# Sixteen resident tiles of token rows instead of eight in the expert stage of an attention and mixture-of-experts kernel

## The chip, the cores and the metric

The kernel runs on one core of a Trainium2 chip. The metric is the device time of one execution in microseconds (us), lower is better. The engines are named as in the profile: PE is TensorE's matmuls and PEld its weight loads, DVE is VectorE, ACT is ScalarE, POOL is GpSimd, SP is SyncE, which here issues most DMAs. A "q" behind an engine's name (PEldq, SPq) means its sequencer: register, branch, wait and DMA-issuing instructions.

## What is computed

One transformer layer over x of shape 8 x 512 x 128 (4096 tokens), all in float32: layer norm, attention with 8 query heads over one shared key and value head, residual, then a second layer norm and a mixture of 9 experts of which each token takes its best two:

```
x = x + attention(layernorm(x))
logits = layernorm(x) @ Wr                       # 9 experts
w, idx = top_k(softmax(logits), 2); w = w / sum(w)
for each expert e that a token chose:
    x_token += w_e * ((silu(h @ Wg[e]) * (h @ Wu[e])) @ Wd[e])      # h = layernorm(x), 128 -> 352 -> 128
```

## The kernel before

**Attention.** The eight batches of 512 tokens are worked off one after the other, with a loop whose body holds two batches on PE, ACT and DVE (batches 1 to 6) and one on POOL. While batch b is in attention, the tokens of an earlier batch get their experts: DVE counts each token's place in its expert's list, and POOL scatters the rows (128 values, the row number of the result, and the weight: 130 words) to a list in HBM, `xs_dram`, with indirect DMAs (`dispatch`, line 401, eight per batch).

**Expert stage.** The lists are cut into 72 tiles of 128 rows (`TILES`); a tile belongs to one expert. The number of each tile's first row and expert are computed at run time on DVE and read into registers from the tables `row_tab` (by SP, line 345) and `e_tab` (by PE, line 793). A tile passes through the engines so:

1. SP loads its rows from `xs_dram` (`load_tile`, line 349, DMA on line 352).
2. PE transposes them (line 801). ACT and DVE copy the transpose out of PSUM in two parts (lines 994 and 1372).
3. PE forms the gate and the up product (three matmuls each, lines 524, 525, 528); ACT applies silu (line 999), DVE multiplies (line 1362).
4. PE transposes the hidden rows (line 816), DVE copies them (line 1368), PE multiplies by Wd (line 827).
5. ACT scales the result with the row's weight and writes it to `ys` (`m_result`, line 1001), and POOL scatters it to `y_dram` by the row numbers in the loaded rows (`results`, line 495, DMA on line 499).

PE works these in a fixed order. In the slot of tile i it does: the transpose of tile i+1, the gate and up products of tile i, the transpose of the hidden rows of tile i-1, and the down product of tile i-2. The down product of tile j is the last work in the slot of tile j+2, so ACT makes its result as PE begins the slot of tile j+3.

**Groups.** `NX` is 8. The token rows `xs` and the results `ys` have eight places each, with one semaphore per place for the loads (`xs_in`) and one for the scatters (`y_out`). The nine groups of eight tiles are all alike, `expert_group(g, first, last)`: groups 0, 1 and the last (8) are written out, groups 2 to 7 are the turns of a loop on each engine (POOL's loop holds groups 2 to 8; SP's loop groups 3 to 8). The load of a tile waits until the scatter of the tile eight back has landed, since it goes to the same place of `xs`, and because of that alone ACT can write `ys` with no wait of its own.

Every four tiles PE loads four expert numbers into registers (line 838), and at the first tile of each group, between the gate and the up product, once more the two of the last tiles of the group before (line 843):

```
                    if i % 4 == 0:
                        e = (list(e) if i else []) + list(experts(g * NX + i, 4))
                    if not (last and i == NX - 1):
                        m_transpose(*tile(g, i + 1))
                    m_product(g, i, e[i], False)
                    if i == 0 and not first:
                        old = experts(g * NX - 2, 2)
```

**What runs beside groups 0 and 1.** The last batch's tokens are still being placed. DVE does this between tiles (lines 1386 to 1409): in group 1 it finishes their places (`place`, tile 9), sets `dve_tab` to 2 (line 1399), and computes the tables of the other 48 tiles, after which `dve_tab` is 3 (line 1238, tile 14). PE waits for 3 ahead of group 2 (line 870). POOL puts the last batch's eight dispatch DMAs between the results of group 1, two ahead of each of the results of tiles 11 to 14 (line 512). The first 24 tiles (`EARLY`) come from rows that are in HBM already. SP's order is:

```
            load_group(0)
            load_group(1)

            sp.wait_ge(dve_tab, 2)
            for n in range(0, E, 3):
                ...
                    sp.dma_start(xs_dram[bass.ds(ends[i], 128), :], padrows[:, n + i, :]).then_inc(fill_out, 16)
            load_group(2)
```

The nine DMAs of the loop write rows of padding behind each expert's list (line 369). Then SP waits for the tables, the padding and all dispatches (`xs_out`, line 374) and goes into its loop. At the end it waits for the last scatter into each place (line 379), loads the results (line 382), DVE adds them to x, and SP stores x.

Of the kernel before, what the change touches and what calls it, by code (L numbers as in the profile page):

```python
# [48 lines left out]
ROW = D + 2  # L49
# [8 lines left out]
GROUPS = TILES // NX  # L58
# [56 lines left out]
def block_kernel(nc, x, wq, bq, wkv, bkv, wo, wr, wg, wu, wd, consts, dest, positions, out):  # L115
    ctx = ExitStack()
    with ctx:
# [115 lines left out]
        xs, = carve(wgu_in[:, :, :].rearrange("p a n -> p (a n)"), [(NX, ROW)])  # L233
# [59 lines left out]
        xs_in = [sem(f"xs_in{i}") for i in range(NX)]  # L293
        y_out = [sem(f"y_out{i}") for i in range(NX)]
# [18 lines left out]
        def _(sp):  # L313
# [35 lines left out]
            def load_tile(g, i, row):  # L349
                if not (isinstance(g, int) and g == 0):  # L350
                    sp.wait_ge(y_out[i], g * 16)
                sp.dma_start(xs[:, i, :], xs_dram[bass.ds(row, 128), :]).then_inc(xs_in[i], 16)

            def load_group(g):
                rows = []
                for i in range(0, NX, 4):
                    rows += table_entries(row_tab, g * NX + i, 4, XS_ROWS - 128)
                for i in range(NX):
                    load_tile(g, i, rows[i])

            sp.wait_ge(rows_free, B - 1)
            load_group(0)
            load_group(1)
# [6 lines left out]
            load_group(2)  # L370
# [4 lines left out]
            with sp.Fori(EARLY // NX, GROUPS) as g:  # L375
                load_group(g)

            for i in range(NX):
                sp.wait_ge(y_out[i], 16 * GROUPS)
# [12 lines left out]
        def _(pool):  # L392
# [102 lines left out]
            def results(g, i):  # L495
                pool.wait_ge(m_ys, g * NX + i + 1)
                if not isinstance(g, int):
                    passed(pool)
                pool.indirect_dma_start(  # L499
                    y_dram[:, :], bass.IndirectOffsetOnAxis(ap=xs[:, i, D:D + 1].bitcast(I32), axis=0),  # L500
                    ys[:, i, :], None).then_inc(y_out[i], 16)

            for i in range(NX):
                if i == 6:

                    pool.wait_ge(dve_gap, B)
                    pool.tensor_tensor(e2[:, :], euler[:, :], gap[:, :], ALU.pow).then_inc(pool_e2, 1)
                results(0, i)

            for i in range(NX):  # L510
                if 3 <= i < 3 + SCATTERS // 2:
                    dispatch(B - 1, 2 * (i - 3), 2 * (i - 3) + 2)
                results(1, i)
            with pool.Fori(2, GROUPS) as g:
                for i in range(NX):
                    results(g, i)

        @block.tensor
        def _(pe):  # L520
# [276 lines left out]
            def m_transpose(g, i):  # L797
                pe.wait_ge(xs_in[i], g * 16 + 16)
                if not (isinstance(g, int) and g * NX + i == 0):
                    pe.wait_ge(m_xTl, g * NX + i)  # L800
                pe.transpose(bank[0][:, 0:D], xs[:, i, 0:D], ident).then_inc(m_xT, 1)

            def m_product(g, i, e, up):
                if not up:
                    pe.wait_ge(m_xTl, g * NX + i + 1)
                at = e * (2 * I) + (I if up else 0)
                pairs(bank[(4 if up else 2) + i % 2][:, 0:I], [x[:, i % 2, :] for x in xsT],
                      [w[:, bass.ds(at, I)] for w in wgu_flat]).then_inc(m_u if up else m_g, 1)

            def m_hidden_t(g, i):  # L810
                j = g * NX + i
                pe.wait_ge(m_hid, j + 1)
                if not (isinstance(g, int) and j < 1):
                    pe.wait_ge(m_hTc, j)
                for c in range(IC):
                    last = pe.transpose(bank[6][:, c * 128:(c + 1) * 128],  # L816
                                        hid[:, i % 2, c * 128:(c + 1) * 128], ident)
                last.then_inc(m_hT, 1)

            def m_down(g, i, e, last_tile=False):  # L820
                j = g * NX + i
                if last_tile:
                    pe.wait_ge(m_hTc, j + 1)
                if not (isinstance(g, int) and j < 1):
                    pe.wait_ge(m_ys, j)
                for c in range(IC):
                    last = pe.matmul(bank[7][:, 0:D], hidT[:, i % 2, c * 128:(c + 1) * 128],  # L827
                                     wd_flat[:, bass.ds(e * (IC * D) + c * D, D)], start=(c == 0),
                                     stop=(c == IC - 1))
                last.then_inc(m_y, 1)  # L830

            def tile(g, i):
                return (g + i // NX, i % NX)

            def expert_group(g, first, last):
                for i in range(NX):
                    if i % 4 == 0:
                        e = (list(e) if i else []) + list(experts(g * NX + i, 4))
                    if not (last and i == NX - 1):
                        m_transpose(*tile(g, i + 1))  # L840
                    m_product(g, i, e[i], False)
                    if i == 0 and not first:
                        old = experts(g * NX - 2, 2)
                    if first and i == 1:
                        pe.wait_ge(act_oT, B)
                    m_product(g, i, e[i], True)
                    if not (first and i == 0):
                        m_hidden_t(*tile(g, i - 1))
                    if not (first and i < 2):
                        m_down(*tile(g, i - 2), old[i] if i < 2 else e[i - 2])  # L850
                    if isinstance(g, int):
                        if (g, i) == (0, 0):
                            residual(B - 1, False)
                        elif (g, i) == (0, 4):
                            normed(B - 1, False)
                        elif (g, i) == (0, 5):
                            logits(B - 1, False)
                        elif (g, i) == (1, 1):
                            ranks(B - 1, False)
# [15 lines left out]
            m_hidden_t(GROUPS - 1, NX - 1)  # L875
            m_down(GROUPS - 1, NX - 2, old[0])
            m_down(GROUPS - 1, NX - 1, old[1], last_tile=True)

        @block.scalar  # L880
        def _(act):
# [109 lines left out]
            def m_rows(g, i):  # L991
                j = g * NX + i
                act.wait_ge(m_xT, j + 1)
                act.copy(xsT[0][:, i % 2, :], bank[0][:, 0:D]).then_inc(m_xTc, 1)

            def m_silu(g, i):
                j = g * NX + i
# [3 lines left out]
            def m_result(g, i):  # L1001
                j = g * NX + i

                act.wait_ge(m_y, j + 1)
                act.activation(ys[:, i, :], bank[7][:, 0:D], ACT.Copy,  # L1005
                               scale=xs[:, i, D + 1:D + 2]).then_inc(m_ys, 1)

            def tile(g, i):
                return (g + i // NX, i % NX)

            def expert_group(g, first, last):
                for i in range(NX):
                    if not (last and i == NX - 1):
# [11 lines left out]
            expert_group(0, True, False)  # L1025
            expert_group(1, False, False)
            with act.Fori(2, GROUPS - 1) as g:
                expert_group(g, False, False)
            expert_group(GROUPS - 1, False, True)
            m_result(GROUPS - 1, NX - 2)  # L1030
            m_result(GROUPS - 1, NX - 1)
# [3 lines left out]
        def _(dve):  # L1035
# [322 lines left out]
            def m_hidden(g, i):  # L1358
                j = g * NX + i
# [5 lines left out]
            def m_hidden_t(g, i):  # L1365
                j = g * NX + i
# [3 lines left out]
            def m_rows_rest(g, i):  # L1370
                dve.wait_ge(m_xTc, g * NX + i + 1)
# [3 lines left out]
            def tile(g, i):  # L1375
                return (g + i // NX, i % NX)

            def expert_group(g, first, last):
                for i in range(NX):
                    if not (last and i == NX - 1):  # L1380
# [5 lines left out]
                    if isinstance(g, int):  # L1386
# [10 lines left out]
                        elif (g, i) == (1, 1):  # L1397
                            place(B - 1)
                            dve.tensor_copy(fill_i[:, :], fill[:, :]).then_inc(dve_tab, 1)
                        elif (g, i) == (1, 2):  # L1400
                            expert_tiles(False)
                        elif (g, i) == (1, 3):
                            late_rise()
                        elif (g, i) == (1, 4):
                            tile_experts(TILES - EARLY)
                        elif (g, i) == (1, 5):
                            tile_skips(False, TILES - EARLY)
                        elif (g, i) == (1, 6):
# [5 lines left out]
            expert_group(0, True, False)  # L1414
            expert_group(1, False, False)
            with dve.Fori(2, GROUPS - 1) as g:
                expert_group(g, False, False)
            expert_group(GROUPS - 1, False, True)
            m_hidden_t(GROUPS - 1, NX - 1)
# [31 lines left out]
```

## Time and profile before

| | |
|---|---|
| median of three runs | 658.05 us (657.57 to 658.83) |
| the profiled execution | 658.56 us |
| its span in the trace | 656.7 us |
| PE busy in the span | 600.8 us (91%) |
| expert stage, from PE's first tile transpose to its last down product | 467.4 to about 632.7 us |
| results loaded, added and stored | 634 to 657 us |

The page of the profile gives busy time by engine, the span in 40 slices, the DMA queues, the chain of work that ended last, and the costliest groups of instructions. The timeline of one engine lists instructions in order of time; in brackets stands how long the engine had been idle before and what ended that. "issue" there is time in which the engine waited for nothing that the profile shows. Times are microseconds from the start of the span.

### The profile page before, as it was taken

The page shows a single profiled execution, that of the slowest core. Times are in us where ns is not written, and L with a number is a line of the kernel's source. Part 1 is how long each engine was busy: PE and PEld are TensorE (multiplying, and loading weights), DVE is VectorE, ACT ScalarE, POOL GpSimd, SP SyncE. Part 2 cuts the span into 40 slices and gives each one's busy share as a digit, 9 for nine tenths or more (in the row PEclk, how much of TensorE's full clock was granted, in tenths as well). Part 3 has the DMA queues.
Part 4 walks back from the last instruction along what each step waited for, and adds up shares of the span by engine and source line. Part 5 has one row for each costly group of instructions (what it writes and reads, how often), then busy time and mean ns, then how long its engine had stood idle before and what let it go on. Part 6 is the DMA issues. An engine that isn't in the chain of part 4 may idle for free.

```text
span 656.7 us, 13818 instructions
## 1 busy us (share of the span) xinstructions
PE 600.8 (91%) x3787; PEld 520.1 (79%) x3788; DVE 453.4 (69%) x1432; ACT 400.2 (61%) x1095; POOL 413.8 (63%) x503
## 2 busy tenths in 40 slices
PE   8899899999989999998999999999998999999940
PEld 6688788778768877876787787788797999999940
DVE  5768676876867687686768768787578555655626
ACT  3777676677577667756766775767544444444420
POOL 4998964696478469647846974775555644435430
PEclk9999999999999999999999999999999999999985
DMA  9221400000000000000000000001013222222229
GB/s 271 77 68 45 121 1 1 10 26 1 2 22 13 0 9 25 0 2 22 13 0 9 25 0 1 21 24 24 28 55 102 74 60 62 59 60 60 66 90 321
DMA packets 34856, 30.74 MB, mean 47 GB/s; under 512 B 4880, under 2 KB 31216, under 8 KB 34800
## 3 DMA queue, kind: packets, MB, share of 16 engines
q1 hardware_dynamic: 30160, 20.51, 11.2%
q0 software_dynamic: 4352, 8.99, 4.1%
q10 hardware_dynamic: 288, 0.66, 0.3%
q8 instruction: 16, 0.26, 0.2%
q14 instruction: 40, 0.33, 0.2%
HBM read 17.93 MB, written 12.21 MB: 46 GB/s over the span
## 4 chain that ended last, share of the span: by engine, by line
PE 50%; POOL 21%; DVE 12%; issue 10%; DMA 3%; ACT 3%; POOLq 0%; SPq 0%; DVEq 0%; ACTq 0%
POOL xs_dram L407 9%; PE bank L524 8%; PE bank L528 7%; PE bank L525 7%; PE bank L632 6%; PE bank L827 6%; POOL pr L429 5%; PE bank L653 3%; PE bank L816 3%; POOL qT L422 2%; POOL qT L420 2%; PE bank L657 2%; DVE pr L1110 1%; DVE qT_in L1098 1%; PE bank L649 1%
## 5 line engine op out<-in xcount | busy, mean ns | idle before, releaser
L912 ACT ACTIVATE pr<-pr,nmax 128x128 f32<-128x128 f32 (+3 forms) x256 | 141.8, 555 | 100.9 <-DVE nmax L1110 100.3
L429 POOL TENSOR_TENSOR pr<-pr,rinv 128x128 f32<-128x128 f32 (+2 forms) x192 | 115.4, 631 | 44.6 <-DVE rinv L1117 44.1
L499 POOL DMA_INDIRECT y_dram<-pr,wgu_in x72 | 69.1, 960 | 76.4 <-ACT pr L1005 71.4
L1110 DVE CUSTOM_DVE_ANT_0 pr<-bank,cst 128x128 f32<-128x128 f32 (+3 forms) x256 | 114.0, 487 | 4.1 <-PE bank L528 1.0
L632 PEld LDWEIGHTS bank<-cst,pr 128*128 128x128 f32 x640 | 75.5, 141 | 41.6 <-POOL pr L429 12.7
L632 PE MATMUL bank<-cst,pr 128*128 128x128 f32 x640 | 91.7, 275 | 10.3 <-POOL pr L429 7.7
L1098 DVE SCALAR_TENSOR_TENSOR qT_in<-bank,bq_sb,pe_sb 128x512 f32<-128x512 f32 x64 | 47.9, 749 | 61.5 <-PE bank L528 54.7
L422 POOL TENSOR_TENSOR qT<-qT_in,qT 128x512 fp32r<-128x512 f32 x64 | 82.1, 1283 | 5.2
L420 POOL CAST qT<-qT_in 128x512 fp32r<-128x512 f32 x64 | 39.8, 621 | 71.1 <-DVE qT_in L1098 70.2
L407 POOL DMA_INDIRECT xs_dram<-payload,slot x64 | 63.8, 997 | 17.7 <-issue 15.0
L1005 ACT ACTIVATE pr<-bank,wgu_in 128x128 f32<-128x128 f32 x72 | 26.5, 368 | 77.2 <-PE bank L827 77.2
L926 ACT COPY pT<-bank 128x384 f32<-128x384 f32 x128 | 59.5, 480 | 19.4 <-PE bank L632 19.2
L524 PE MATMUL bank<-kT,qT 128*128 128x256 f32 (+2 forms) x192 | 69.9, 364 | 0.8 <-POOL qT L422 0.8
L525 PE MATMUL bank<-kT,qT 128*128 128x256 f32 (+2 forms) x192 | 64.9, 338 | 0.0
L528 PE MATMUL bank<-kT,qT 128*128 128x256 f32 (+2 forms) x192 | 64.7, 337 | 0.0
L827 PE MATMUL bank<-wd_sb,pr 128*128 x432 | 60.1, 275 | 0.7 <-ACT pr L1005 0.7
L524 PE MATMUL bank<-wgu_sb,xsT 128*128 x144 | 53.6, 372 | 1.8 <-issue 1.8
L827 PEld LDWEIGHTS bank<-wd_sb,pr 128*128 128x128 f32 x432 | 53.9, 192 | 0.9 <-issue 0.8
L1362 DVE TENSOR_TENSOR pr<-pT,bank 128x352 f32<-128x352 f32 x72 | 37.4, 520 | 23.6 <-ACT pT L999 17.6
L919 ACT ACTIVATE pr<-pr,rinv 128x512 f32<-128x512 f32 x64 | 46.5, 727 | 8.5 <-DVE rinv L1117 8.5
L653 PE MATMUL bank<-pT,vw 128*128 128x384 f32 x128 | 51.6, 485 | 0.0
L1121 DVE TENSOR_TENSOR pTl<-bank,pTh 128x512 fp32r<-128x512 f32 x64 | 43.5, 680 | 10.5 <-ACT pTh L926 10.0
(177 smaller groups left out, 1488.8 us busy)
## 6 DMA issues: line engine op xcount, KB each, us to landing
wgu_in<-xs_dram SPq DMA_DIRECT2D x72, 65.0 KB, 1.9
x_all<-L_attn_x SPq DMA_DIRECT2D x8, 256.0 KB, 5.4
out<-x_all SPq DMA_DIRECT2D x8, 256.0 KB, 6.0
wgu_in<-L_ffn_Wg SPq DMA_DIRECT2D x9, 176.0 KB, 2.3
wgu_in<-L_ffn_Wu SPq DMA_DIRECT2D x9, 176.0 KB, 2.6
wd_sb<-L_ffn_Wd SPq DMA_DIRECT2D x2, 576.0 KB, 6.3
y_dram<-pr,wgu_in POOLq DMA_INDIRECT x72
xs_dram<-payload,slot POOLq DMA_INDIRECT x64, 2.3
```

The lines of the kernel that those rows point to most:

```text
L407: pool.indirect_dma_start(xs_dram[:, :], bass.IndirectOffsetOnAxis(ap=slot[:, k, t:t + 1], axis=0), payload[:, t, k, :], None).then_inc(xs ...
L422: pool.tensor_tensor(qT[1][:, h % 2, :], qT_in[:, h % 2, :], qT[0][:, h % 2, :].bitcast(F32), ALU.subtract).then_inc(pool_ql, 1)
L429: pool.tensor_tensor(p, p, rinv[:, h % 2, qt:qt + 1].broadcast_to((128, (qt + 1) * 128)), ALU.mult).then_inc(pool_pn, 1)
L499: pool.indirect_dma_start(y_dram[:, :], bass.IndirectOffsetOnAxis(ap=xs[:, i, D:D + 1].bitcast(I32), axis=0), ys[:, i, :], None).then_inc( ...
L524: pe.matmul(out, w[0], x[0], start=True, stop=False)
L525: pe.matmul(out, w[1], x[0], start=False, stop=False)
L528: return pe.matmul(out, w[0], x[1], start=False, stop=True)
L632: last = pe.transpose(t_bank[j][:, n * 128:(n + 1) * 128], pr[:, h % 2, PR[qt] + kt * 128:PR[qt] + (kt + 1) * 128], ident)
L653: pe.matmul(o_bank[:, 128:T], vw13[:, 0, w], pT13[:, h % 2, 0:384], start=False, stop=False)
L827: last = pe.matmul(bank[7][:, 0:D], hidT[:, i % 2, c * 128:(c + 1) * 128], wd_flat[:, bass.ds(e * (IC * D) + c * D, D)], start=(c == 0), s ...
L912: act.activation(p, p, ACT.Exp, bias=nmax[:, h % 2, qt:qt + 1], scale=-1.0, accum_out=rsum[:, h % 2, qt:qt + 1]).then_inc(act_p, 1)
L1110: dve.tensor_tensor_reduce(out=pr[:, h % 2, PR[qt]:PR[qt + 1]], in0=s_bank[qt], in1=cst[:, C_MASK + T - w:C_MASK + T], scale=-SCALE, scala ...
```

## The change

`xs` gets a second part of eight places in memory of its own (`xs_1`), so sixteen tiles of token rows lie on chip (`NB` is 16). `xs_in` and `y_out` become sixteen semaphores each. The stage is cut into rounds of sixteen tiles: round 0 is written out, rounds 1 to 3 are the turns of the loops, and the last eight tiles (`REST`) are written out again. `ys` keeps eight places, so ACT now waits for the scatter of the tile eight back before it writes one. SP's loads come in the same order as before, in halves of a round; the load of a tile waits for the scatter of the tile sixteen back. The side work of the last batch stays at the same tiles.

```diff
+NB = 2 * NX
+ROUNDS = TILES // NB
+REST = TILES - ROUNDS * NB
...
-        xs, = carve(wgu_in[:, :, :].rearrange("p a n -> p (a n)"), [(NX, ROW)])
+        xs_0, = carve(wgu_in[:, :, :].rearrange("p a n -> p (a n)"), [(NX, ROW)])
+        xs_1 = sb("xs_1", [128, NX, ROW])
+        xs = [(xs_0, xs_1)[i // NX][:, i % NX, :] for i in range(NB)]
...
-            load_group(0)
-            load_group(1)
+            load_tiles(0, 0, NX)
+            load_tiles(0, NX, NX)
...
-            load_group(2)
+            load_tiles(1, 0, NX)
...
-            with sp.Fori(EARLY // NX, GROUPS) as g:
-                load_group(g)
-
-            for i in range(NX):
-                sp.wait_ge(y_out[i], 16 * GROUPS)
+            load_tiles(1, NX, NX)
+            with sp.Fori(2, ROUNDS) as g:
+                load_tiles(g, 0, NX)
+                load_tiles(g, NX, NX)
+            load_tiles(ROUNDS, 0, NX)
+
+            for i in range(NB):
+                sp.wait_ge(y_out[i], 16 * (ROUNDS + (1 if i < REST else 0)))
...
-            expert_group(0, True, False)
-            expert_group(1, False, False)
+            expert_round(0, True, False)
             pe.wait_ge(dve_tab, 3)
-            with pe.Fori(2, GROUPS - 1) as g:
-                expert_group(g, False, False)
-            expert_group(GROUPS - 1, False, True)
+            with pe.Fori(1, ROUNDS) as g:
+                expert_round(g, False, False)
+            expert_round(ROUNDS, False, True)
...
                 act.wait_ge(m_y, j + 1)
-                act.activation(ys[:, i, :], bank[7][:, 0:D], ACT.Copy,
-                               scale=xs[:, i, D + 1:D + 2]).then_inc(m_ys, 1)
+                if not (isinstance(g, int) and j < NX):
+
+                    act.wait_ge(y_out[(i + NX) % NB], g * 16 + (16 if i >= NX else 0))
+                act.activation(ys[:, i % NX, :], bank[7][:, 0:D], ACT.Copy,
+                               scale=xs[i][:, D + 1:D + 2]).then_inc(m_ys, 1)
```

ACT's, DVE's and POOL's loops change as PE's does. `expert_round` is `expert_group` with `NB` for `NX` (`REST` in the last).

## Rows read from the trace of the kernel before

**Rows 1.** The page, part 1: busy time of each engine, share of the span, instructions.
```profile
PE 600.8 (91%) x3787; PEld 520.1 (79%) x3788; DVE 453.4 (69%) x1432; ACT 400.2 (61%) x1095; POOL 413.8 (63%) x503
```

**Rows 2.** Busy time by stretch, four turns of the loop (columns: busy us and instructions).
```profile
core 0: us, PE busy (x) PEld busy (x) DVE busy (x) ACT busy (x) POOL busy (x), PEclk, DMA share, GB/s
...
528.00:596.00 68.00, 66.96 (x510) 65.39 (x509) 40.66 (x95) 31.00 (x94) 30.44 (x32) 1.00 0.22 60
```

**Rows 3.** Timeline of PE: transposes of tiles 15, 16, 17, 18 and 22.
```profile
start us, us, engine line op out<-in xcount [idle before <-releaser]
501.85 0.27 PE L801 MATMUL bank<-cst,wgu_in 128*128 128x128 f32 x1
...
506.01 0.33 PE L801 MATMUL bank<-cst,wgu_in 128*128 128x128 f32 x1 [1.93 <-DMA wgu_in<-xs_dram]
...
508.18 0.27 PE L801 MATMUL bank<-cst,wgu_in 128*128 128x128 f32 x1
...
510.68 0.27 PE L801 MATMUL bank<-cst,wgu_in 128*128 128x128 f32 x1
...
520.07 0.32 PE L801 MATMUL bank<-cst,wgu_in 128*128 128x128 f32 x1 [0.94 <-DMA wgu_in<-xs_dram]
```

**Rows 4.** Timeline of PE: transposes of tiles 25, 26, 33 and 57, and an idle time.
```profile
526.46 0.33 PE L801 MATMUL bank<-cst,wgu_in 128*128 128x128 f32 x1
...
527.64 0.43 PE L524 MATMUL bank<-wgu_sb,xsT 128*128 x1 [0.32 <-issue]
...
529.22 0.27 PE L801 MATMUL bank<-cst,wgu_in 128*128 128x128 f32 x1
...
543.76 0.33 PE L801 MATMUL bank<-cst,wgu_in 128*128 128x128 f32 x1
...
595.63 0.32 PE L801 MATMUL bank<-cst,wgu_in 128*128 128x128 f32 x1
```

**Rows 5.** PE's sequencer: expert numbers into registers (all), the loop's branch (525 to 527 us).
```profile
L793 PEldq TENSOR_LOAD <-e_tab x27: 328/335/714, 467.4 to 628.5; - x27
...
L871 PEldq COMPARE_BRANCH  x1: 217/217/217, 525.5 to 525.5; - x1
```

**Rows 6.** Timeline of SP from 493 us: loads, padding, loads; and its register loads.
```profile
495.00 0.85 SPq L352 DMA_DIRECT2D wgu_in<-xs_dram  x2
...
496.75 5.99 SPq L369 DMA_DIRECT2D xs_dram<-padrows  x9
...
503.67 1.41 SPq L352 DMA_DIRECT2D wgu_in<-xs_dram  x3
...
L345 SPq TENSOR_LOAD <-fill_i x3: 680/692/749, 495.9 to 500.5; - x3
```

**Rows 7.** Timeline of DVE: the instructions that set `dve_tab` to 2 and to 3.
```profile
493.91 0.17 DVE L1399 CAST fill_i<-fill 128x9 int32<-128x9 f32 x1
...
505.81 0.17 DVE L1238 TENSOR_SCALAR e_tab<-ej 128x48 int32<-128x48 f32 x1
```

**Rows 8.** POOL's timeline (last dispatch, result of tile 14), that scatter's landing, ACT's result of tile 19.
```profile
514.52 0.96 POOL L407 DMA_INDIRECT xs_dram<-payload,slot  x1 [0.30 <-issue]
515.78 0.96 POOL L499 DMA_INDIRECT y_dram<-pr,wgu_in  x1 [0.30 <-issue]
...
515.78 2.25 DMA y_dram<-pr,wgu_in
...
522.46 0.37 ACT L1005 ACTIVATE pr<-bank,wgu_in 128x128 f32<-128x128 f32 x1 [1.02 <-PE bank L827]
```

**Rows 9.** SP's waits at the end (line 379): count, ns of one.
```profile
L379 SPq EVENT_SEMAPHORE  x4: 17/28/28, 631.1 to 636.2; - x4
```

**Rows 10.** Code fetches: PE's queue (page), the other queue at 180 to 411 and 292 to 300 us.
```profile
q8 instruction: 16, 0.26, 0.2%
...
q14 instruction: 20, 0.16, 0.2%
...
q14 instruction: 4, 0.03, 1.3%
```

**Rows 11.** The attention loop: DVE after its branch back; busy time of one turn.
```profile
182.63 0.75 DVE L1098 SCALAR_TENSOR_TENSOR qT_in<-bank,bq_sb,pe_sb 128x512 f32<-128x512 f32 x1 [2.89 <-issue]
...
180.00:296.00 116.00, 109.83 (x643) 91.22 (x642) 83.49 (x288) 80.50 (x218) 79.06 (x100) 1.00 0.03 10
```

More of the change, by code:

```diff
@@ L292, in block_kernel @@
         fill_out = sem("fill_out")
[L293 to L294 removed]
+        xs_in = [sem(f"xs_in{i}") for i in range(NB)]
+        y_out = [sem(f"y_out{i}") for i in range(NB)]
         m_xT = sem("m_xT"); m_g = sem("m_g"); m_u = sem("m_u"); m_hT = sem("m_hT"); m_y = sem("m_y")
@@ L507, in _ @@
                     pool.tensor_tensor(e2[:, :], euler[:, :], gap[:, :], ALU.pow).then_inc(pool_e2, 1)
+                if NX + 3 <= i < NX + 3 + SCATTERS // 2:
+                    dispatch(B - 1, 2 * (i - NX - 3), 2 * (i - NX - 3) + 2)
                 results(0, i)
[L510 to L515, printed above, removed]
+            with pool.Fori(1, ROUNDS) as g:
+                for i in range(NB):
                     results(g, i)
+            for i in range(REST):
+                results(ROUNDS, i)
         @block.tensor
@@ L832, in tile, with expert_round @@
             def tile(g, i):
-                return (g + i // NX, i % NX)
-            def expert_group(g, first, last):
-                for i in range(NX):
+                return (g + i // NB, i % NB)
+            def expert_round(g, first, last):
+                for i in range(REST if last else NB):
                     if i % 4 == 0:
-                        e = (list(e) if i else []) + list(experts(g * NX + i, 4))
-                    if not (last and i == NX - 1):
+                        e = (list(e) if i else []) + list(experts(g * NB + i, 4))
+                    if not (last and i == REST - 1):
                         m_transpose(*tile(g, i + 1))
@@ L1001, in m_result, with expert_round @@
             def m_result(g, i):
-                j = g * NX + i
+                j = g * NB + i
                 act.wait_ge(m_y, j + 1)
-                act.activation(ys[:, i, :], bank[7][:, 0:D], ACT.Copy,
-                               scale=xs[:, i, D + 1:D + 2]).then_inc(m_ys, 1)
+                if not (isinstance(g, int) and j < NX):
+                    act.wait_ge(y_out[(i + NX) % NB], g * 16 + (16 if i >= NX else 0))
+                act.activation(ys[:, i % NX, :], bank[7][:, 0:D], ACT.Copy,
+                               scale=xs[i][:, D + 1:D + 2]).then_inc(m_ys, 1)
             def tile(g, i):
[L1009 to L1013, printed above, removed]
+                return (g + i // NB, i % NB)
+            def expert_round(g, first, last):
+                for i in range(REST if last else NB):
+                    if not (last and i == REST - 1):
                         m_rows(*tile(g, i + 1))
@@ L1024, in _ @@
             output(B - 1)
[L1025 to L1031, printed above, removed]
+            expert_round(0, True, False)
+            with act.Fori(1, ROUNDS) as g:
+                expert_round(g, False, False)
+            expert_round(ROUNDS, False, True)
+            m_result(ROUNDS, REST - 2)
+            m_result(ROUNDS, REST - 1)
         @block.vector
@@ L1375, in tile, with expert_round @@
             def tile(g, i):
[L1376 to L1380, printed above, removed]
+                return (g + i // NB, i % NB)
+            def expert_round(g, first, last):
+                for i in range(REST if last else NB):
+                    if not (last and i == REST - 1):
                         m_rows_rest(*tile(g, i + 1))
```

77 lines of the change are left out of this document (38 added, 39 removed).

## The prediction

> **What bounds the kernel now.** I read the page first for the busiest engine. PE is busy 91% of the span [rows 1], and in the expert stage nearly all of it: 66.96 of 68.00 us over four turns of the loop, at a granted clock of 1.00, while DVE, ACT and POOL are busy 40.66 us or less [rows 2]. So time can come only from the few places where PE stands still, and I looked for those in PE's own timeline, at the distance from one tile's transpose to the next. Inside a turn it is (543.76 - 529.22)/7 = 2.077 us [rows 4]. That is what PE's own work takes, and the change leaves it alone. Two kinds of place are longer.
>
> First, loads. The transpose of tile 16 comes 506.01 - 501.85 = 4.16 us after that of tile 15, 2.08 too late, and the bracket names the load as releaser. That of tile 22 comes 520.07 - 510.68 = 9.39 us after tile 18, where four tiles take 8.31: 1.08 too late, again a load [rows 3].
>
> Second, the edges of the loop's turns. From tile 25 to tile 57 lie 595.63 - 526.46 = 69.17 us, where 32 tiles take 66.46. Four edges cost 2.71 us, 0.68 each; the reader can see one as the step of 2.76 us from tile 25 to 26, in which PE idles 0.32 us for nothing but issue between gate and up product [rows 4]. 
>
> **The change, part by part.**
>
> *Tile 16.* SP issues its load at 503.67, behind the nine padding DMAs that begin at 496.75 [rows 6]. They need `dve_tab` 2, which DVE sets at 493.91 + 0.17 = 494.08 [rows 7], but SP is then still held by the loads of group 1, which wait for group 0's scatters; the last two go out at 495.00 to 495.85 [rows 6]. With sixteen places those loads wait for nothing and are gone long before. The first padding DMA follows the last load by 496.75 - 495.85 = 0.90 us, mostly a register read of 0.69 [rows 6]; from 494.08 that gives 494.98, 1.77 us earlier. The load of tile 16 moves with it to 501.90, and since PE took the tile 506.01 - 503.67 = 2.34 us after the issue, to a transpose at 504.24. That is 0.31 behind PE's own pace (501.85 + 2.08 = 503.93).
>
> *Tile 17, what is late next.* DVE finishes the tables at 505.81 + 0.17 = 505.98 whatever SP does [rows 7], since nothing before tile 16 changes on PE. PE waits for that ahead of tile 17's transpose (line 870), and DVE does tile 16's second part only after it. In the old kernel both were covered by the late load: tile 17 came at 508.18. Now PE's sequencer starts from 505.98 with no lead: a register read of 0.335 and the instructions around it, which at the loop's edge make up the way from 525.5 + 0.217 to the transpose at 526.46, 0.74 us [rows 4, 5]. So tile 17 is transposed at about 506.75 (its own pace would be 506.3 to 506.4), and tile 18 a tile and an edge's second read later. Before, that step was 510.68 - 508.18 = 2.50; without lead it can be the 2.76 of the other edges [rows 3, 4]. Tile 18 comes at 509.3 to 509.5 instead of 510.68: a gain of 1.2 to 1.4, and I take 1.2.
>
> *Tile 22.* Its load waited for tile 14's scatter, which POOL issues only at 515.78, behind the last dispatch, and which lands 2.25 us later [rows 8]. Now it waits for tile 6's, landed long ago; SP issues tiles 16 to 23 in one run from 501.90. The 1.08 us go.
>
> *Tile 24.* SP now stands before the wait for all dispatches with eight loads behind it already. The last dispatch is issued at 514.52 [rows 8] and does not move (POOL's order is the same and starts from tile 10's result, which is before any change). It should land as a scatter does, in 2.25 us, so at 516.8; a register read and 2.34 us later, by 519.9, tile 24 can be transposed. PE wants it at 509.4 + 6 x 2.08 = 521.9. Covered, with 2 us to spare.
>
> *Edges.* Old branches back stood at tiles 24, 32, 40, 48 and 56; now at 32 and 48. Three go, 3 x 0.68 = 2.0 us. Bounds: nothing, if a longer turn has a dearer edge; 3 x 0.76 = 2.3, by the dearest that I saw. At tiles 24, 40 and 56 only the read of four numbers stays, which inside a turn is free.
>
> *ACT's new wait.* One more instruction per tile, and it can block: behind it in ACT's queue stand the next tile's copy and silu, for which PE waits. Tile 22's result needs tile 14's scatter, landed at 515.78 + 2.25 = 518.03. Tile 19's result came at 522.46 [rows 8], tile 22's three tiles and an edge later, about 529.4, and 3 us earlier now: more than 8 us of cover. In the loop the scatter lands about 4 us after the result, with 16.6 us allowed. Cost nothing; ACT is busy 31 of 68 us [rows 2]. If POOL lagged by over four tiles, this cover would be gone.
>
> *End.* SP waits for sixteen semaphores instead of eight, and the eight new ones lie behind the one that lands last. Four instructions did eight waits, 0.028 us each [rows 9], with gaps between them of that size; four more cost 0.1 to 0.3 us. I take 0.2. The extra loads at 445 us collide with nothing that PE waits for.
>
> Sum: 1.2 + 1.1 + 2.0 - 0.2 = 4.1 us off the profiled execution's 658.56, so 654.5. That execution stands 0.5 above the median of 658.05; against the median I forecast 653.9. A measurement of this kernel can tell about 0.2%, 1.3 us, from no change.
>
> **A rule against the change.** A loop's longer turn is more code to hold. In attention, DVE idles 2.89 us right after its branch back [rows 11], and four pieces of code are fetched between 292 and 300 us, around the next branch back [rows 10]; so there an edge costs four times mine. PE however makes a turn of 643 + 642 matmuls and weight loads there [rows 11] while the queue list of 180 to 411 us has q14's 20 pieces and no entry for q8, which carries PE's larger ones [rows 10]. Sixteen expert tiles are 16/32.8 of 510 + 509, about 500 [rows 2], and DVE's about 46 against 288. The Trainium skill ("Runtime: NRT & Kernel Launch", Instruction fetch mechanics) says that a taken branch to a page outside the current window of two forces a fetch before execution goes on. By that rule PE's longer body would fetch at each branch back; PE's attention loop contradicts it for PE, DVE's bears it out for DVE.
>
> **The rivals.**
>
> *Edges keep their total (7%).* If an edge's price grows with the turn, the three saved are paid back in the other two and the gain is 1.2 + 1.1 - 0.2: 656.0. For: the idle time is unexplained issue. Against: the same reads inside a turn are free.
>
> *The stall stays at tiles 16 to 24 (8%).* DVE's tables or the last dispatch are later than reckoned and take what the loads give: 2.0 - 0.2 plus at most 0.5: 655.9.
>
> *Code fetches at the branches back: slower (6%).* Place: PE's branches at tiles 32 and 48. Price: DVE's 2.89 plus the longer piece; a q8 piece takes 0.2% x 656.7 = 1.3 us and a q14 piece 1.3% x 16 x 8/4 = 0.4 [rows 10], so 3.8 per edge, 7.6 in all: 661.5. It decides from 2.1 us per edge. On DVE alone it costs less: DVE has 0.8 us of slack per tile, which leaves 2.1 per edge, and the time is as before. For: DVE in attention. Against: PE in attention.
>
> *No real change (3%).* The wait eight back only moves from SP to ACT and blocks there: 658. The cover of 8 us speaks against it.
>
> The forecast has the remaining 76%. It ranges from 652.6 (full 2.1 at tile 16, 2.3 for edges, no cost at the end, a run's scatter) to 654.8. To hold 8 in 10 the range reaches to the two rivals at 656: 652.5 to 656.2. Faster by over 0.2% has those three cases, 0.91; within 0.2% the last rival and the DVE form of the fetches, 0.04; slower 0.05.
>
> **What would show it.** PE's transpose of tile 16 near 504.2, of 17 near 506.8, 18 near 509.4, no idle time at 22; SP's padding from 495.0; steps of 2.08 us at tiles 24, 40, 56 and 2.7 at 32 and 48; ACT idle only for PE's down product. Wrong: a load as releaser at tile 24, q8 fetches in the rounds, an ACT wait on a scatter, edges above 2 us.

## The result and the profile after

The changed kernel takes 654.18 us (median of five runs, 653.26 to 654.41) where the kernel before takes 658.05 in the same session: a ratio of 0.9937, 95% interval 0.9921 to 0.9952. That is 3.9 us faster; the forecast was 653.9. The profiled execution took 654.11 us with a span of 652.3, so 4.4 us less in either than before.

The place to look is again PE's timeline, at the transposes of tiles 15 to 18, 22, 25, 26, 33 and 34 (the transpose is now line 809; the numbers answer to [rows 3] and [rows 4]):

```profile
502.29 0.27 PE L809 MATMUL bank<-cst,xs 128*128 128x128 f32 x1
...
504.69 0.33 PE L809 MATMUL bank<-cst,wgu_in 128*128 128x128 f32 x1 [0.17 <-DMA wgu_in<-xs_dram]
...
507.41 0.32 PE L809 MATMUL bank<-cst,wgu_in 128*128 128x128 f32 x1 [0.40 <-issue]
...
510.05 0.27 PE L809 MATMUL bank<-cst,wgu_in 128*128 128x128 f32 x1
...
518.32 0.27 PE L809 MATMUL bank<-cst,wgu_in 128*128 128x128 f32 x1
...
524.54 0.27 PE L809 MATMUL bank<-cst,xs 128*128 128x128 f32 x1
...
526.60 0.27 PE L809 MATMUL bank<-cst,xs 128*128 128x128 f32 x1
...
541.10 0.31 PE L809 MATMUL bank<-cst,wgu_in 128*128 128x128 f32 x1
...
543.90 0.27 PE L809 MATMUL bank<-cst,wgu_in 128*128 128x128 f32 x1
```

Read distances, not clock times, since the whole stage began 0.79 us later in this execution (its first tile's transpose at 468.19 instead of 467.40). From tile 15 to 16 it is now 2.40 us instead of 4.16, and 0.17 us of idle time for a load is left of 1.93. From 16 to 17 it is 2.72 instead of 2.17: here is a new idle time, 0.40 us with no releaser. From 25 to 26 it is 2.06 instead of 2.76, and from 33 to 34, where a branch back still stands, 2.80 against 2.78.

All distances from one tile's transpose to the next that differ from before by more than 0.05 us, worked out from the timelines, with one edge that did not change (34); the rest of the sum lies in steps that differ by less:

| step into tile | before | after | gain |
|---|---|---|---|
| 10 (a register read at tile 8 is gone) | 2.30 | 2.06 | 0.24 |
| 14 | 2.26 | 2.18 | 0.08 |
| 16, 17, 18 | 4.16, 2.17, 2.50 | 2.40, 2.72, 2.64 | 1.76 - 0.55 - 0.14 = 1.07 |
| 22, 23 | 3.17, 2.19 | 2.07, 2.07 | 1.22 |
| 25, 26 | 2.13, 2.76 | 2.07, 2.06 | 0.76 |
| 34 (branch stays) | 2.78 | 2.80 | -0.02 |
| 42, 58 (branch gone) | 2.71, 2.77 | 2.06, 2.06 | 1.36 |
| 50 (branch stays) | 2.86 | 2.70 | 0.16 |
| first to last transpose | 158.06 | 153.09 | 4.97 |

SP's timeline shows the causes of the steps at 16 and 22: padding 1.2 us earlier than in [rows 6], although everything around it is half a microsecond later, then all eight loads of tiles 16 to 23 in one run, and the loads of tiles 24 to 31 from 518.18:

```profile
495.54 6.29 SPq L375 DMA_DIRECT2D xs_dram<-padrows  x9
502.80 4.00 SPq L358 DMA_DIRECT2D wgu_in<-xs_dram  x8
518.18 5.16 SPq L358 DMA_DIRECT2D xs<-xs_dram  x8
```

The chain that ended last shows the end: behind the landing of the last scatter (629.21 + 2.22) SP passes seven wait instructions of 0.02 to 0.03 us with gaps as long between them before it issues the first load of results at 631.86. Before there was one.

```profile
629.21 2.22 DMA y_dram<-pr,wgu_in
631.43 0.02 SPq L388
631.45 0.03 issue
631.49 0.03 SPq L388
...
631.79 0.03 SPq L388
631.82 0.04 issue
631.86 0.33 SPq L391
```

In the queues' list for 524 to 606 us there is one code piece on q8 (it comes before 540 us, ahead of both of PE's branches back) and two on q14, over two branches back on each engine:

```profile
q8 instruction: 1, 0.02, 0.1%
q14 instruction: 2, 0.02, 0.1%
```

The later start of the stage goes in part with TensorE's clock. In this execution PE's granted clock fell to half, its level of 1.2 GHz, between 301 and 302 us and was back before 306 us; the kernel before kept 1.00, its level of 2.4 GHz. The rows for 302 to 305 us, after and then before (PE, PEld, DVE, ACT, POOL busy; the first of the last three numbers is the clock):

```profile
302.00:305.00 3.00, 2.81 (x7) 2.24 (x8) 1.00 (x3) 2.46 (x7) 2.68 (x5) 0.50 0.13 44
302.00:305.00 3.00, 3.00 (x17) 2.65 (x18) 2.16 (x7) 2.50 (x8) 2.67 (x5) 1.00 0.14 44
```

Just ahead of it PE had twice stood idle for DVE, 1.29 and 1.26 us; in the kernel before these were 1.26 and 1.26, and the clock did not fall. Over all the profiles, from the end of the second idle time to the first tile's transpose it took 165.5 to 165.6 us in the seven without such a fall and 166.0 to 167.0 us in the six with one. So 0.43 of the 0.79 us goes with the clock, and 0.36 was there before it.

### The profile page after: what moved, and what is told of

The parts are those of the page before. It is cut to its first block, busy times and chain, and to the rows that moved or that the text cites. A ratio compares the mean times of both kernels' runs of the same rounds, so it can differ in the third digit from the quotient of the medians.

```text
span 652.3 us, 13780 instructions
## 1 busy us (share of the span) xinstructions
PE 599.8 (92%) x3787; PEld 520.7 (80%) x3788; DVE 453.7 (70%) x1432; ACT 399.7 (61%) x1095; POOL 413.2 (63%) x503
## 4 chain that ended last, share of the span: by engine, by line
PE 54%; POOL 17%; DVE 11%; issue 9%; DMA 3%; ACT 3%; SPq 2%; DVEq 0%; POOLq 0%; ACTq 0%
PE bank L532 8%; PE bank L536 8%; PE bank L533 8%; POOL xs_dram L416 7%; PE bank L835 6%; PE bank L640 6%; POOL pr L438 5%; PE bank L661 3%; PE bank L824 3%; POOL qT L431 2%; PE bank L665 2%; POOL qT L429 2%; DMA wd_sb<-y_dram 2%; DVE pr L1119 1%; PE bank L658 1%
## 5 line engine op out<-in xcount | busy, mean ns | idle before, releaser
L508 POOL DMA_INDIRECT y_dram<-pr,wgu_in x40 | 38.4, 960 | 36.6 <-ACT pr L1015 33.7
L508 POOL DMA_INDIRECT y_dram<-pr,xs x32 | 30.6, 957 | 34.5 <-ACT pr L1015 32.9
```

Source lines behind the costliest of these rows:

```text
L508: pool.indirect_dma_start(y_dram[:, :], bass.IndirectOffsetOnAxis(ap=xs[i][:, D:D + 1].bitcast(I32), axis=0), ys[:, i % NX, :], None).then ...
```

## The experiments

All start from the changed kernel, each with one or a few edits. The medians of the kernel before lay between 658.05 and 659.49 us in the four sessions, a spread as large as what most of these edits are worth. Two stretches of the profiled execution that most of the edits don't touch move as well: the start of the stage lay between 467.0 and 469.4 us over all the profiles, and from the last transpose to the end of the span it took 29.6 to 31.2 us. A part of this goes with the clock: of the 29 runs of the kernel before in the sessions of e1 to e11, the seven with a mean granted clock of 0.984 took 657.6 to 658.5 us, and the two with the lowest (0.971 and 0.974) 661.4 and 661.5; a straight line through all gives some 2.4 us for 0.01. So the verdicts below rest on steps between transposes and on the length of the stage (first to last transpose). The length was 153.09, 153.08 and 153.07 us in three kernels whose PE code is the same (changed, e4, e7); single steps still moved between these three, that into tile 17 by 0.23 us and those at the edges by up to 0.10.

| kernel | stage, us | last transpose to end | median, us | ratio to before (95%) |
|---|---|---|---|---|
| before | 158.06 | 31.2 | 658.05 | |
| changed | 153.09 | 31.0 | 654.18 | 0.9937 (0.9921 to 0.9952) |
| e1 rounds only | 155.77 | 30.3 | 655.89 | 0.9949 (0.9930 to 0.9968) |
| e2 wait later | 152.43 | 30.0 | 653.16 | 0.9920 (0.9901 to 0.9939) |
| e3 one read of six | 155.73 | 30.2 | 655.57 | 0.9948 (0.9932 to 0.9964) |
| e4 order of end waits | 153.08 | 29.6 | 652.44 | 0.9906 (0.9890 to 0.9922) |
| e5 second read of four | 152.14 | 30.7 | 652.82 | 0.9893 (0.9875 to 0.9911) |
| e6 PE written out | 151.21 | 30.7 | 651.76 | 0.9877 (0.9858 to 0.9896) |
| e7 results in 16 places | 153.07 | 30.9 | 654.20 | 0.9918 (0.9900 to 0.9936) |
| e8 = e2 + e4 + e5 | 151.45 | 29.7 | 650.98 | 0.9867 (0.9848 to 0.9886) |
| e9 = e8 + e6 | 150.68 | 30.4 | 650.85 | 0.9891 (0.9873 to 0.9910) |
| e10 all written out | 151.20 | 30.7 | 651.47 | 0.9898 (0.9882 to 0.9915) |
| e11 = e9, loads first | 150.82 | 30.8 | 650.20 | 0.9876 (0.9860 to 0.9893) |

Each ratio is to runs of the kernel before in the same session, whose medians were 658.05 (changed), 658.57 (e1 to e4), 659.49 (e5 to e8) and 658.26 (e9 to e11).

**e1: the longer turns alone.**

```diff
-        xs = [(xs_0, xs_1)[i // NX][:, i % NX, :] for i in range(NB)]
+        xs = [xs_0[:, i % NX, :] for i in range(NB)]
...
-                if not (isinstance(g, int) and g == 0):
-                    sp.wait_ge(y_out[i], g * 16)
+                if not (isinstance(g, int) and g == 0 and i < NX):
+                    sp.wait_ge(y_out[(i + NX) % NB], g * 16 + (16 if i >= NX else 0))
...
-                if not (isinstance(g, int) and j < NX):
-
-                    act.wait_ge(y_out[(i + NX) % NB], g * 16 + (16 if i >= NX else 0))
```

> Rounds of sixteen tiles and their loops stay, but the token rows go back to eight places and each load waits for the scatter eight tiles back; ACT's own wait is left out, as in the kernel before. If places and turns are two separate gains, this one keeps the turns' and loses the places': PE's step from tile 15 to 16 is back near 4.1 us and that to tile 22 near 3.1, while the steps to tiles 26, 42 and 58 are 2.07 and those to 34 and 50 about 2.75; the time is some 2.1 to 2.4 us under the kernel before, 655.8, and 1.8 above the changed one. Rival: the edges only got cheaper because loads were far ahead; then tiles 26, 42 and 58 cost 2.7 again and the time is 658.

PE's timeline of this kernel, tiles 15, 16, 22, 25 and 26:

```profile
502.05 0.27 PE L809 MATMUL bank<-cst,wgu_in 128*128 128x128 f32 x1
...
506.06 0.33 PE L809 MATMUL bank<-cst,wgu_in 128*128 128x128 f32 x1 [1.78 <-DMA wgu_in<-xs_dram]
...
520.37 0.32 PE L809 MATMUL bank<-cst,wgu_in 128*128 128x128 f32 x1 [1.29 <-DMA wgu_in<-xs_dram]
...
526.68 0.27 PE L809 MATMUL bank<-cst,wgu_in 128*128 128x128 f32 x1
...
528.75 0.27 PE L809 MATMUL bank<-cst,wgu_in 128*128 128x128 f32 x1
```

Both loads are releasers again (4.01 us into tile 16, 3.52 into tile 22), and the step into 26 is 2.07; so are those into 42 and 58. Into 34 and 50 it is 2.76 and 2.85. So the longer turns have a gain of their own: of the stage's 4.97 us they give 158.06 - 155.77 = 2.29, and the places, added to them, 155.77 - 153.09 = 2.68. Places without longer turns were not run. The step into 22 came out 0.4 above what was expected, for a reason the trace shows: the load waits for POOL's scatter of tile 14, and POOL's row of dispatches and scatters goes at its own pace (515.97 us here, 515.78 before). Tile 22 is transposed 52.62 us behind the first tile, where the kernel before has 52.67, so what PE had gained ahead of it was lost in this wait.

**e2: PE's wait for the tables moved behind tile 16.** Tiles 16 to 23 are in the early table, so PE needs `dve_tab` 3 only ahead of the read for tile 24.

```diff
+                    if i == NX and not first:
+                        pe.wait_ge(dve_tab, 3)
                     if i % 4 == 0:
...
-            pe.wait_ge(dve_tab, 3)
             with pe.Fori(1, ROUNDS) as g:
```

> PE waits for the tables (dve_tab 3) ahead of the read for tile 24, in each turn, and no more ahead of tile 16. If tile 17 came 0.55 us late because PE's sequencer started from that wait with no lead, the steps to tiles 17 and 18 shrink from 2.72 and 2.64 to about 2.1 and 2.4, and the time falls by 0.6 to 0.8 us. Rival: tile 17 is late because DVE makes tile 16's second part only after the tables; then PE's idle time ahead of it stays near 0.4 us, now put down to DVE, and the time does not move.

Tiles 16 to 18 of this kernel:

```profile
504.27 0.33 PE L809 MATMUL bank<-cst,wgu_in 128*128 128x128 f32 x1 [0.20 <-DMA wgu_in<-xs_dram]
...
506.42 0.27 PE L809 MATMUL bank<-cst,wgu_in 128*128 128x128 f32 x1
...
509.00 0.27 PE L809 MATMUL bank<-cst,wgu_in 128*128 128x128 f32 x1
```

The step into 17 is 2.15 and has no idle time ahead of it; into 18 it is 2.58, not the 2.4 expected. The stage is 0.66 us shorter. So the new stall at tile 17 was the sequencer, which had to start from the wait, and not DVE's copy, which this edit leaves behind the tables. What the sequencer did in that time, e6 shows.

**e3: one register read at the edge instead of two.**

```diff
+                    if i == 0 and not first:
+                        six = list(experts(g * NB - 2, 6))
+                        old, e = six[:2], six[2:]
-                    if i % 4 == 0:
+                    elif i % 4 == 0:
...
-                    if i == 0 and not first:
-                        old = experts(g * NB - 2, 2)
```

> At the first tile of a round PE reads six expert numbers in one register load, where the changed kernel reads four and then two more between the gate and the up product. If the edge costs 0.7 us because two reads in short order use up the sequencer's lead, the steps to tiles 34 and 50 fall from 2.75 to 2.1 to 2.3 and the entry's (tile 18) with them, 1.2 to 1.8 us in all. Rival: the branch back itself costs the 0.7; then the idle time moves ahead of the transposes of tiles 33 and 49 and the sum of the two steps stays 4.85.

The stage got 2.6 us longer, which neither theory had. The step into 34 did fall to 2.18, but that into 33 rose from 2.07 to 3.35, and the two make 5.53. The view of PE's register reads in the window 540 to 543 us shows why, and the timeline what it does to tile 33:

```profile
L801 PEldq TENSOR_LOAD <-e_tab x1: 1576/1576/1576, 541.3 to 541.3; - x1
```

```profile
543.07 0.33 PE L809 MATMUL bank<-cst,wgu_in 128*128 128x128 f32 x1 [1.12 <-issue]
```

A read of six numbers takes 1.58 us here. In the other kernels reads of four mostly take 0.33 and those of two 0.53 to 0.75. The edit thus changed the price of a read along with their number, and can't decide between the two theories; it does show that the kind of a read counts.

**e4: the end's waits in the order in which the scatters land.**

```diff
-            for i in range(NB):
+            for i in list(range(REST, NB)) + list(range(REST)):
                 sp.wait_ge(y_out[i], 16 * (ROUNDS + (1 if i < REST else 0)))
```

> At the end SP waits first for the eight scatter semaphores that are complete long before, and then for the eight that end last. If the added waits behind the last landing cost what the forecast said, the way from the last scatter's issue to SP's first load of results falls from 2.65 us to the 2.3 of the kernel before, and the time by 0.2 to 0.35 us. Rival: the longer way is scatter of the landing; then it stays between 2.3 and 2.65 without order, and the time does not move.

The chain's end in this kernel has one wait behind the landing, and SP's load follows 630.78 - 628.47 = 2.31 us after the scatter, as before:

```profile
628.47 2.22 DMA y_dram<-pr,wgu_in
630.70 0.02 issue
630.71 0.03 SPq L388
630.74 0.04 issue
630.78 3.63 DMA vw<-y_dram
```

That is 0.34 us less than in the changed kernel, as expected. The median fell by 1.7, which this edit does not explain: in the profile the rest lies in the start of the stage and in the landing of the results. e8, e9 and e11 carry the same edit and have 29.7, 30.4 and 30.8 us from the last transpose to the end, the kernels without it 30.0 to 31.2, so no more than the 0.34 can be put down to it. The six runs here had a mean granted clock of 0.984 against 0.980 in the changed kernel's five; by the 2.4 us for 0.01 above, that is some 0.8 us, an estimate.

**e5: the second read takes four numbers, two of them unused.**

```diff
-                        old = experts(g * NB - 2, 2)
+                        old = list(experts(g * NB - 4, 4))[2:]
...
-            old = experts(TILES - 2, 2)
+            old = list(experts(TILES - 4, 4))[2:]
```

> As the changed kernel, but the second register read at a round's first tile takes four expert numbers from a place divisible by four and uses two of them. In the last runs a read of four such numbers took 0.33 us, one of two 0.54 to 0.75, one of six 1.5. If an edge is paid by the length of the second read, the steps to tiles 18, 34 and 50 fall by 0.2 to 0.4 us each (from 2.64, 2.80 and 2.70), and the time by 0.6 to 1.0. Rival: the lead is lost to the branch and the number of reads, not their length; then the steps stay within 0.1 and the time too.

Two reads at tile 32's edge, both now 0.33 us:

```profile
L801 PEldq TENSOR_LOAD <-e_tab x2: 332/332/333, 540.5 to 541.4; - x2
```

The steps into 34 and 50 are 2.43 and 2.43, 0.37 and 0.27 less, as expected; into 18 it is 2.50, only 0.14 less; into 66 2.06 (2.22 in the changed kernel). The stage is 0.95 us shorter; 0.27 of that is at tile 17, which this edit was not expected to touch: the step is 2.45 us here, and 2.53 to 2.76 in the changed kernel, e4 and e7, where its code is the same.

**e6: PE's rounds written out.**

```diff
-            with pe.Fori(1, ROUNDS) as g:
+            for g in range(1, ROUNDS):
```

> As the changed kernel, but PE's rounds 1 to 3 are written out instead of turned as a loop; both reads stay. If the edge is the branch back and the register arithmetic behind it, the steps to tiles 18, 34 and 50 fall to about 2.2, what the written-out edge at tile 66 costs, 1.4 to 1.6 us in all. Rival: PE's code, now fetched throughout the stage in pieces of 16 KB, comes late; then more entries on the q8 queue and idle times for issue in the middle of rounds, and the time is the same or worse.

Tiles 16 and 17, 33 and 34, and the code pieces of 524 to 606 us:

```profile
504.77 0.33 PE L809 MATMUL bank<-cst,wgu_in 128*128 128x128 f32 x1 [0.21 <-DMA wgu_in<-xs_dram]
...
507.03 0.30 PE L809 MATMUL bank<-cst,wgu_in 128*128 128x128 f32 x1
...
540.75 0.27 PE L809 MATMUL bank<-cst,wgu_in 128*128 128x128 f32 x1
...
542.82 0.27 PE L809 MATMUL bank<-cst,wgu_in 128*128 128x128 f32 x1
```

```profile
q8 instruction: 6, 0.10, 0.5%
```

The step into 34 is 2.07, the pace inside a round, and so are those into 50 and 66, although both reads are still made and the second still takes 0.54 us.
The step into 18, expected at 2.2, stayed at 2.67: there the wait for the tables takes the lead, branch or no branch. The step into 17 was not named in the expectation and fell from 2.72 to 2.26, with the wait still in its place. The first read behind the wait shows why. In the changed kernel it starts at 506.8 us, after instructions that set up the loop, 0.4 us behind the end of the tables at 506.42; here it starts at 506.5, where the tables end at 506.48 (changed kernel, then e6):

```profile
L801 PEldq TENSOR_LOAD <-e_tab x1: 338/338/338, 506.8 to 506.8; - x1
L801 PEldq TENSOR_LOAD <-e_tab x1: 347/347/347, 506.5 to 506.5; - x1
```

From the end of the tables to tile 17's transpose it is 0.99 us in the changed kernel (0.82 to 0.99 in e4, e5 and e7, which have the same wait and loop) and 0.55 here and in e10. So the stall at tile 17 was the wait and the loop's entry one behind the other, and the entry is 0.27 to 0.44 us of it. In all the stage is 1.88 us shorter, where 1.4 to 1.6 were expected.

**e7: sixteen places for results, no wait on ACT.**

```diff
+        ys_1 = vw13[:, 2, :].rearrange('p (a n) -> p a n', n=D)
...
-                    ys[:, i % NX, :], None).then_inc(y_out[i], 16)
+                    (ys, ys_1)[i // NX][:, i % NX, :], None).then_inc(y_out[i], 16)
...
-                if not (isinstance(g, int) and j < NX):
-
-                    act.wait_ge(y_out[(i + NX) % NB], g * 16 + (16 if i >= NX else 0))
-                act.activation(ys[:, i % NX, :], bank[7][:, 0:D], ACT.Copy,
+                act.activation((ys, ys_1)[i // NX][:, i % NX, :], bank[7][:, 0:D], ACT.Copy,
```

> As the changed kernel, but results have sixteen places too and ACT does not wait for a scatter. If that wait has 8 us of cover, all steps stay within 0.05 us and the time within 0.1% of the changed kernel. Rival: the added instruction or the wait holds ACT's next copies; then ACT's copies come earlier after PE's transposes and the step of 2.07 us or the edges shrink.

The stage is 153.07 against 153.09, the medians 654.20 and 654.18. ACT's wait is free. The steps into 17 and 50 do differ by more than the 0.05 expected (2.53 against 2.72, 2.78 against 2.70), as they do between kernels with the same PE code.

**e8 and e9: the edits together.** e8 is e2, e4 and e5 in one kernel; e9 adds e6.

> Three edits on the changed kernel together: PE's wait for the tables ahead of tile 24, the end's waits in the order in which the scatters land, and the second read of four numbers. If they are independent, the stage shortens by 0.65 plus what the second read gives, and the end by 0.33: 1.0 us without it and up to 2.0 with it, so 652.2 to 653.2 as a median where the changed kernel has 654.2. Rival: they overlap at tiles 17 and 18, where both the wait and the read act; then tile 18's step falls no further than with the wait alone (2.58).

> The last run's three edits, and PE's rounds written out. The edits at the edges are not independent: written-out rounds already step by 2.07 us at tiles 34, 50 and 66 whatever the second read takes. So against the changed kernel's stage of 153.1 us from first to last tile transpose: 0.57 at tile 17, 0.3 to 0.5 at 18, 0.7 and 0.6 at 34 and 50, 0.15 at 66, which gives 150.6 to 150.8; with 0.33 at the end some 650.2 us as a median, 0.5 to 0.8 under the last run. Rival: without the late wait and the branches PE catches up with what feeds it (a load, a DVE copy), and steps above 2.1 appear at other tiles.

In e8 the stage is 1.64 us shorter and the step into 18 falls to 2.39, below the 2.58 of the wait alone, so they add up (0.66 and 0.95 make 1.61). The median, 650.98, lies 1.2 us below the range that was expected, which the edits do not explain; a mean granted clock of 0.984 goes with it, as in e4. In e9 the steps into 17, 18, 34, 50 and 66 are 2.16, 2.15, 2.07, 2.07 and 2.07, and the stage is 150.68, as expected. The start of the round still shows, above all in the step of 2.50 into tile 16. The medians of e8 and e9 (650.98, 650.85) can't be told apart, where 0.5 to 0.8 us between them were expected; the stage can (151.45, 150.68).

**e10: all engines written out.**

> As the changed kernel, but the rounds are written out on all five engines. If only PE's own branches cost time, this equals the run with PE alone written out (stage 151.2 us, median 651.8) within 0.2%. Rival: code fetches of ACT, DVE and POOL, which now run through more code, hold a tile here and there; then steps above 2.1 us appear at tiles without an edge and the time is longer than with PE alone.

Stage 151.20 against 151.21 with PE alone: the branches of the other four engines cost nothing.

**e11: e9 with the loads of tiles 16 to 23 ahead of the padding.**

> As the kernel with four edits, and SP issues the loads of tiles 16 to 23 ahead of the nine padding DMAs. If tile 16's remaining 0.3 us is the padding ahead of its load, the step to tile 16 falls from 2.4 to 2.07 and no load is a releaser on PE any more; the time falls by 0.3. Rival: DVE's tables, which end in the same microsecond, hold tile 17 instead: the step to 17 grows by what 16 gives, and the time stays.

No load is a releaser any more, but the steps into 16, 17 and 18 are 2.19, 2.30 and 2.48, 6.97 in all, where e9 has 2.50, 2.16 and 2.15, 6.81. What the load gave, the next two tiles took back, and the stage is 0.14 us longer than in e9. That DVE's tables are what holds them was the expectation's rival. The trace speaks for it at tile 17: PE may transpose a tile only when DVE has made the second part of the one before, and here DVE ends the tables at 506.34 and that part at 506.54, while PE's pace would have had tile 17 at 506.45 and it came at 506.68. No run took the tables away from there, so this is not shown by experiment.

## Why the prediction held, and where it did not

*The number.* The forecast of 653.9 us is 0.3 from the median, and a part of that is luck. For the stage the prediction had 1.2 + 1.1 + 2.0 = 4.3 us, and the stage gave 4.97, 0.67 more. That was taken back by the later start of 0.79 us, which the prediction did not have and which moves from run to run; the last stretch gave 0.2 us where the prediction counted it as 0.2 lost. Without the later start the profiled execution would have come out over a microsecond below its forecast of 654.5, and not at 654.11.

*Tile 16.* Forecast: 0.31 us behind PE's pace; measured 2.40 - 2.08 = 0.32. The cause is right, since the padding begins 1.2 us earlier. Two errors in the working cancelled. With everything around it 0.44 us later, the load should have gone out at 501.90 + 0.44 = 502.34; it went out at 502.80, as the padding took longer. But PE took the tile 504.69 - 502.80 = 1.89 us after the issue and not the 2.34 of the kernel before.

*Tiles 17 and 18.* Forecast: 17 late by the wait for the tables and the sequencer's missing lead, and 1.2 us left as gain. Measured: an idle time of 0.40 ahead of 17, and 1.07. e2 shows that the wait has a part in it, as named, and e6 that the loop's entry behind it is the other: 0.99 us from the tables to the transpose, where the prediction's way of 0.74 to 0.77 us was too short. Either edit alone takes most of the stall away.

*Tile 22.* Forecast 1.08; measured 1.10, and another 0.12 in the next step, which a stall makes longer too (2.19 against 2.07 us). e1 shows that it comes from the places.

*Tile 24, what is late next.* Forecast: covered by 2 us. SP issues its load at 518.18, which with the 2.34 us of the prediction allows a transpose at 520.5; it came at 522.47.

*Edges.* Forecast 3 x 0.68 = 2.0 us; tiles 24, 40 and 56 gave 0.76 + 0.65 + 0.71 = 2.1. The cause was named only by half: the sequencer's lost lead is right (e6), but of the second read the prediction took the number and not the kind (e5). The edge that stays at tile 48 was 0.16 cheaper; edges with the same code measured 0.61 to 0.79 over the profiles.

*ACT's wait.* Forecast nothing behind 8 us of cover; without the wait the stage is 0.02 us shorter (e7).

*The end.* Forecast 0.2 within 0.1 to 0.3; measured 0.34, outside it. The prediction took it for four more wait instructions; there were six more behind the landing (seven instead of one), each 0.06 us with its gap.

*Missed.* The register read at tile 8 is gone as well, since a round no longer starts there: 0.24 us that the sum lacks.

*The rule against the change.* PE's branches back cost 2.80 - 2.07 = 0.73 and 0.63 us in a turn of sixteen tiles, and 0.64 to 0.79 in the turns of eight before, so the longer body has no dearer edge. The Trainium skill ("Runtime: NRT & Kernel Launch", Instruction fetch mechanics) says that a taken branch out of the window of two pages forces a fetch. e6 brings six pieces of PE's code for the 39.6 tiles of 524 to 606 us; at 16 KB each (0.10 MB for six), sixteen tiles are some 39 KB, an estimate, and so more than two such pieces. Yet over both branches the changed kernel has one q8 piece, and none at the second branch: PE does not fetch for them here, as its attention loop had said. The same section says that kernels prefer to be written out where possible. e6 bears this out for another reason: 1.9 us, all at the edges and the loop's start.

## What to carry to other kernels

Look for the steps that are longer than the pace of the busiest engine, and ask of each what holds it: a load behind a place not yet free and a branch that takes the sequencer's lead look alike as a loss per group of tiles, and are cured by different edits. When a late load goes, look at what the same moment had hidden; here a wait for tables, a loop's entry and a register read came out with 0.7 us, and moving the wait to where the tables are used gave nearly all of that back. Put waits that are long satisfied ahead of the one that lands last, and keep slow register reads away from the place right behind a branch or a wait. And when a median says more than the steps do, look at the granted clock of the runs before giving the edit the credit.

## What was not expected of the hardware

A read of four numbers from the table into PE's registers took 0.33 us in the median (single ones up to 0.58), one of two 0.53 to 0.75, and one of six 1.48 to 1.58; SP's reads of three took 0.68 to 0.75. In these kernels the reads of four all began at a multiple of four, so whether it is the count or the place that makes them quick was not told apart. And two things moved with the same code: DVE's idle time after its branches back in attention, 2.84 to 3.19 us over the profiles, and PE's granted clock, which in six of the thirteen fell to half near 301 us behind much the same idle times (1.26 to 1.54 us, and 1.26 to 1.49 where it did not fall), for less than 5 us in the changed kernel and longer in e7, whose stage began latest (469.4 us). Why it falls in some executions and not in others stays open.
